# Transposing rows on TensorE instead of by DMA, and issuing score tiles in pairs, in a two-layer attention and MLP kernel

## Chip, cores and metric

The kernel runs on one core of a Trainium2 chip. The metric is the device time of one execution in microseconds (us); the time before is the median of three runs. TensorE (PE) has two clock levels, 1.2 and 2.4 GHz, and the profile shows which is granted. VectorE is called DVE, ScalarE ACT, GpSimd POOL and SyncE SP.

## What is computed

64 images of 36 patches are turned into 36 tokens and joined by 128 text tokens, each of 192 numbers. Then come one attention layer and one transformer block, with 12 heads of 16. The second half of the batch, in the block, mixes three widths; where three attention branches are summed, their scores are the same, and the kernel folds the mixture into the weights.

```
h = tok(x); h = concat([h, txt], axis=1)                  # 64 x 164 x 192
# layer A
a = layernorm(layernorm(h)); q, k, v = a @ W_qkv + b
q, k = layernorm per head(q), layernorm per head(k)
h = h + (softmax(q k^T / 4) v) @ W_proj + b_proj
# second layer, kinds L (first 32 images) and S (the others)
y = layernorm(h); y = y + attn(ln(y)); y = y + mlp(ln(y)); h = h + y
```

## The kernel before

A unit is a pair of images in one layer: 32 units of kind A, then 16 of kind L and 16 of kind S, 64 in all. All attention units go through one software pipeline. After them the MLP runs, 32 pairs, which the change does not touch. Tokens of a unit lie in three chunks c of 128 rows: text of the first image, text of the second, and the image tokens of both (rows 0 to 35 and 64 to 99).

Numbers of full precision are kept as two f16 parts. `x_norm` (DVE) makes xn, `x_high` (ACT) writes its upper parts to xa and `x_low` (POOL) the rests, 384 columns per chunk. xa has to be transposed into xt before it can be the stationary operand of `qk_product` (three chunks of six matmuls, the first adds the bias) and `v_product`. In the same way `o_norm` (DVE) makes on, `o_high` and `o_low` make os_, which becomes ou for `proj`. Before the change both transposes are DMAs, on SP's queue (`turn_x`, `turn_o`); xt and ou each have one buffer.

Between them q and k of all heads are transposed on PE (`k_transposes`, `q_transposes`, `shift_transposes`, each a set of twelve into one bank) and copied out. Scores are computed twice. `max_scores` fills banks SM with q k^T for the row maxima (`maxes`, DVE), whose negative goes into spare rows of q (`shift`); `exp_scores` fills banks SE with k q^T less the maximum, for `exps` (ACT). Each takes 12 tiles t = 0 to 11 of three heads: t = 4c + g. Tiles of even g read rows 0 to 63 of qT and kT, those of odd g rows 64 to 127, since two heads lie above each other:

```
h = 2 * HG * (g // 2) + g % 2
r = BLK * (h % 2)
```

A tile of chunks 0 and 1 is three matmuls of 64 rows and 164 columns, a tile of chunk 2 six, two per head. Even tiles use one bank of SM or SE, odd tiles the other.

Then `pv_text` and `pv_images` multiply the exps by v (with a column of ones, which gives the denominators), `o_copy` (ACT) brings the sums out, `o_transposes` (PE, f32) turn them, `o_norm` divides, and `adds` adds the projection to the residual.

In kind A alone there is a norm per head of q and k: `qk_square` (ACT), `head_sums` (DVE), `head_log` and `head_power` (ACT), `head_variance`, `head_refine` and `head_norm` (DVE), with `gain` and `head_shift` on POOL around it. `k_high`, `k_low`, `q_high` and `q_low` then split them. `tok` (PE) with `tok_copy` (ACT) makes the image tokens of A.

The order of each engine's work is written out by hand, in its `step(n, K)`: step n holds work of the units n - 1, n, n + 1 and n + 2 (K[-1] to K[2] are their kinds). Engines are tied by semaphores alone, and each works its list in order. Banks: TP (two) hold shift transposes, PV sums and PV transposes in turn; KQ, the same two banks as G0 and G1, hold the q/k products, the v products and the k and q transposes.

Of the kernel before, what the change touches and what calls it, by code (L numbers as in the profile page):

```python
# [13 lines left out]
IMG = 36  # L14
TXT = 128
# [15 lines left out]
C = 3  # L31
# [39 lines left out]
def build(nc, a):  # L71
    ctx = ExitStack()
    with ctx:
# [142 lines left out]
        s_xhi, s_xlo, s_xt = sem("x_hi"), sem("x_lo"), sems("xT_landed")  # L216
# [12 lines left out]
        s_ohi, s_olo, s_ou = sem("o_hi"), sem("o_lo"), sems("ou_landed")  # L229
# [112 lines left out]
        def _(sp):  # L342
# [55 lines left out]
            def turn_rows(src, dst, s_done):  # L398
                sp.dma_start_transpose(dst[:, :, :, :].rearrange("p c t n -> p (c t) n"),
                                       src[:, :, :].rearrange("p c n -> p (c n)")).then_inc(s_done, 16)  # L400

            def turn_x(n):
                if later(n, 1):

                    released(s_vmm, at(plus(n, -1), 2, 2))
                released(s_xlo, at(n, 2, 2))
                turn_rows(xa, xt, s_xt[par(n)])

            def turn_o(n):
                if later(n, 1):  # L410

                    released(s_ype, at(plus(n, -1), 2, 2))
                released(s_olo, at(n, 2, 2))
                turn_rows(os_, ou, s_ou[par(n)])

            def step(n, K):
                if K[2]:
                    load_unit(plus(n, 2), K[2])
                if K[-1]:
                    turn_o(plus(n, -1))  # L420
                if K[2]:
                    turn_x(plus(n, 2))
                if K[-1]:
                    store_unit(plus(n, -1), K[-1])
# [45 lines left out]
        def _(pool):  # L470
# [106 lines left out]
            def step(n, K):  # L577
                if K[1]:
                    gain(plus(n, 1), K[1])
                    head_shift(plus(n, 1), K[1])  # L580
                if K[-1]:
                    o_low(plus(n, -1))
                if K[2]:
                    power(plus(n, 2))
                if K[1]:
                    clear_shift(plus(n, 1))
                if K[2]:
                    x_low(plus(n, 2))
                if K[1]:
                    residual_norm(plus(n, 1), K[1])  # L590
                    residual(plus(n, 1), K[1])
# [67 lines left out]
        def _(act):  # L659
# [8 lines left out]
            def x_high(n):  # L668

                act.wait_ge(s_xn, at(n, C, C))  # L670
                if later(n, 1):

                    act.wait_ge(s_xt[1 - par(n)], at_parity(plus(n, -1), 16))
# [82 lines left out]

            def exps(n, tiles):
# [21 lines left out]
            def o_high(n):  # L779
                act.wait_ge(s_on, at(n, C, C))  # L780
                if later(n, 1):

                    act.wait_ge(s_ou[1 - par(n)], at_parity(plus(n, -1), 16))
                nc.scalar.activation(os_[:, :, 0:D], on[:, :, :], ACT.Copy).then_inc(s_ohi, 1)  # L784

            def step(n, K):
                if K[-1]:
                    exps(plus(n, -1), (8,))
# [937 lines left out]
```

## Time and profile before

| | |
|---|---|
| median of 3 runs | 2448.73 us (2441.76 to 2451.88) |
| profiled execution, own time | 2435.38 us |
| its span, first to last instruction | 2433.6 us |
| PE busy | 2109.0 us (87%), 25808 matmuls |
| DVE busy | 1651.8 us (68%) |
| ACT busy | 1317.9 us (54%) |
| POOL busy | 960.2 us (39%) |
| mean granted PE clock | 0.886 of full |

Busy time is the time in which an engine has an instruction in work; matmuls overlap each other, so PE's share says little about how fast it goes. The first 94 us or so prepare weights, then the attention units follow to about 1960 us, and the MLP fills the rest. Each unit's work is spread over four steps, so what a unit costs is the spacing of the same instruction in successive units.

### The profile page before, as it was taken

Reading aid. Unit: us, or ns where it says so; the run is one execution under the profiler, and the core shown is the slowest. Engines: PE = TensorE matmul, PEld = TensorE weight load, DVE = VectorE, ACT = ScalarE, POOL = GpSimd, SP = SyncE. Lnnn points to the kernel's source line nnn. Section 1 sums busy time; section 2 is a strip of 40 time slices with the busy share of each in tenths; the row PEclk is TensorE's granted clock in tenths of the full one; section 3 lists DMA queues with packets and bytes.
Section 4 is the critical chain, followed back from the end, with each engine's and each line's share of the span. In section 5 each row is a group of like instructions: output and inputs, shape, how many; then the busy total and the mean of one; then the engine's idle time right before and its main releaser. Section 6 shows DMA issues by size and latency. Waiting matters only on the chain. (4 is left out here: it accounts for less than half of the span.)

```text
span 2433.6 us, 69154 instructions
## 1 busy us (share of the span) xinstructions
PE 2109.0 (87%) x25808; PEld 1447.4 (59%) x25808; DVE 1651.8 (68%) x3831; ACT 1317.9 (54%) x2530; POOL 960.2 (39%) x954
## 2 busy tenths in 40 slices
PE   4389998999999998999999899999989677878888
PEld 3256565666666665655565566556555456667777
DVE  5667577777777777666565666656565366679998
ACT  0155466666666666555454555545454343457776
POOL 1234344434443344232222333322232155567775
PEclk9889699999999999888797888878787688999999
DMA  2011111221112111221111111211111112211110
GB/s 87 20 31 41 41 39 39 47 50 39 39 44 54 39 39 44 50 42 43 39 39 39 42 47 46 46 39 39 39 39 34 38 55 58 62 56 46 50 41 26
DMA packets 208133, 106.20 MB, mean 44 GB/s; under 512 B 158240, under 2 KB 195104, under 8 KB 207904
## 3 DMA queue, kind: packets, MB, share of 16 engines
q1 hardware_dynamic: 208032, 104.82, 17.2%
q8 instruction: 68, 1.11, 0.2%
q14 instruction: 33, 0.27, 0.0%
HBM read 40.09 MB, written 26.94 MB: 28 GB/s over the span
## 5 line engine op out<-in xcount | busy, mean ns | idle before, releaser
L1106 DVE TENSOR_REDUCE negmax<-bank 128x3 f32<-128x492 f32 (+1 forms) x768 | 499.6, 667 | 338.7 <-PE bank L1408 338.4
L765 ACT ACTIVATE probs<-bank 128x492 f32<-128x492 f32 (+1 forms) x768 | 430.0, 578 | 259.2 <-PE bank L1408 258.7
L1408 PE MATMUL bank<-qT,kT 64*128 64x164 f16 (+3 forms) x3072 | 367.1, 260 | 45.6 <-DVE qT L1099 41.7
L1408 PE MATMUL bank<-kT,qT 64*128 64x164 f16 (+3 forms) x3072 | 338.1, 247 | 4.4 <-DVE negmax L1106 3.5
L1408 PEld LDWEIGHTS bank<-qT,kT 64*128 64x128 f16 (+3 forms) x3072 | 181.5, 104 | 163.4 <-issue 81.9
L1408 PEld LDWEIGHTS bank<-kT,qT 64*128 64x128 f16 (+3 forms) x3072 | 167.8, 100 | 159.3 <-issue 88.3
L1630 PE MATMUL bank<-w_fc,probs 128*128 128x192 f16 (+5 forms) x3456 | 232.3, 226 | 29.0 <-DVE outb L1240 15.3
L1630 PEld LDWEIGHTS bank<-w_fc,probs 128*128 128x128 f16 (+1 forms) x3456 | 216.9, 104 | 46.4 <-DVE outb L1240 16.2
L556 POOL TENSOR_TENSOR os_<-on,os_ 128x192 f16<-128x192 f32 x64 | 35.2, 550 | 530.4 <-ACT os_ L784 530.4
L859 ACT ACTIVATE gT<-bank,b_fc 128x328 f32<-128x328 f32 x384 | 183.8, 536 | 97.9 <-PE bank L1609 76.2
L682 ACT ACTIVATE qk<-bank 128x384 f32<-128x384 f32 x192 | 94.1, 490 | 216.8 <-PE bank L1322 216.8
L1362 PE MATMUL bank<-idh,qs 128*128 128x128 f16 x1536 | 137.7, 229 | 83.3 <-DVE qs L1118 83.1
L542 POOL TENSOR_TENSOR qk<-qk,gains 128x1152 f32<-128x1152 f32 x32 | 84.7, 2647 | 298.0 <-ACT sq L704 298.0
L1142 DVE SCALAR_TENSOR_TENSOR outb<-bank,resb 128x192 f32<-128x192 f32 x192 | 62.7, 354 | 157.8 <-PE bank L1322 157.7
L1362 PEld LDWEIGHTS bank<-idh,qs 128*128 128x128 f16 x1536 | 91.7, 101 | 122.9 <-DVE qs L1118 60.2
L1099 DVE COPY qT<-bank 128x984 f16<-128x984 f16 x192 | 127.3, 663 | 51.8 <-PE bank L1365 51.8
L1439 PE MATMUL bank<-probs,v 128*32 128x164 f32 x3072 | 156.7, 325 | 0.4 <-ACT probs L765 0.4
L1322 PE MATMUL bank<-w_qkv_A,xt 128*128 128x384 f16 (+1 forms) x960 | 153.3, 296 | 0.0
L1249 DVE TENSOR_TENSOR probs<-gT,probs 128x328 f16<-128x328 f32 x128 | 100.7, 787 | 64.0 <-ACT probs L869 60.4
L635 POOL TENSOR_TENSOR probs<-gT,probs 128x328 f16<-128x328 f32 x128 | 115.4, 909 | 48.9 <-ACT probs L869 48.9
L519 POOL TENSOR_SCALAR resb<-hin,mv,rstd 128x192 f32<-128x192 f32 x96 | 95.7, 1007 | 90.0 <-DVE outb L1142 63.5
L504 POOL TENSOR_TENSOR rstd<-ve,neghalf 128x6 f32<-128x6 f32 x64 | 85.6, 1338 | 90.2 <-DVE ve L1027 90.2
(209 smaller groups left out, 4211.0 us busy)
## 6 DMA issues: line engine op xcount, KB each, us to landing
h_scratch<-outb SPq DMA_DIRECT2D x32, 288.0 KB, 2.2
hin<-h_scratch SPq DMA_DIRECT2D x32, 288.0 KB, 2.7
x_scratch<-outb SPq DMA_DIRECT2D x32, 288.0 KB, 2.1
hin<-in_txt SPq DMA_DIRECT2D x32, 192.0 KB, 2.4
oT<-x_scratch SPq DMA_DIRECT2D x32, 192.0 KB
qk<-h_scratch SPq DMA_DIRECT2D x32, 192.0 KB
out<-outb SPq DMA_DIRECT2D x32, 192.0 KB
patches<-in_patches SPq DMA_DIRECT2D x32, 100.0 KB, 2.1
```

The lines of the kernel that those rows point to most:

```text
L519: nc.gpsimd.tensor_scalar(resb[u][:, c, :], hin[u][:, c, :], mv[u][:, c, 0:1], rstd[u][:, 1, c:c + 1], ALU.subtract, ALU.mult).then_inc(s_ ...
L635: nc.gpsimd.tensor_tensor(gL[b][:, 1, :], gF[i % 2][:, 1, :], gH[b][:, 1, :], ALU.subtract).then_inc(m_lp, 1)
L765: nc.scalar.activation(probs[0:rows, c, heads_of(g), :], SE[t % 2][0:rows, 0:HG * SEQ].rearrange("p (h s) -> p h s", h=HG), ACT.Exp).then_ ...
L859: nc.scalar.activation(gF[i % 2][:, j, :], bank[j][:, 0:TOK], ACT.Gelu, bias=b_fc1[:, row, t:t + 1], scale=1.0 / WS).then_inc(m_g, 1)
L1099: V.tensor_copy(dst[par(n)][:, :, SEQ * b:SEQ * (b + 1)], heads_of_bank(src[b])).then_inc(s_done[b], 1)
L1106: V.tensor_reduce(out=negmax[par(n)][0:rows, c, heads_of(g)], in_=SM[t % 2][0:rows, 0:HG * SEQ].rearrange("p (h s) -> p h s", h=HG), op=AL ...
L1249: V.tensor_tensor(gL[b][:, 0, :], gF[i % 2][:, 0, :], gH[b][:, 0, :], ALU.subtract).then_inc(m_ld, 1)
L1322: last = mm(out, lhs[:, t, :], w[:, slot, cols], start=i == 0 and bias is None, stop=i == 4)
L1362: tr(half(bank_to)[:, t * SEQ:t * SEQ + TXT], src[:, H * b + 2 * t:H * b + 2 * t + 2, :].rearrange("p a k -> p (a k)"), idh[:, :])
L1408: last = mm(bank_of[t % 2][q:q + m, cols], lhs[r:r + BLK, h // 2, o:o + m], rhs[r:r + BLK, h // 2, SEQ * b:SEQ * (b + 1)], start=True, sto ...
L1439: last = mm(TP[b][q:q + 32, g * SEQ:(g + 1) * SEQ], v1[u][:, b, h, :], probs[:, b, h, :], start=g == 0, stop=False, tile_position=(0, q), ...
L1630: last = mm(yacc[c][0:r, 0:ch], g[b][:, j, c * P:c * P + r], w[:, slot, t, :], start=i == 0 and j == 0 and g is gH and slot == 0, stop=i = ...
```

## The change

- `turn_x`, `turn_o` and their DMAs go from SP. `x_transposes` (PE) writes nine 128 x 128 transposes of xa into KQ: chunks 0 and 1 in the first bank, chunk 2 in the second; `ou_transposes` does so for os_ into TP. `rows_copy` (ACT) copies each bank to xt or ou, so two copies each.
- `score_pair` takes the place of `score_tile`: tiles 2j and 2j + 1 are issued with their matmuls in turn, one on the lower and one on the upper 64 rows. It waits until both banks are free; the first tile's semaphore is set by its own last matmul.
- Every engine's `step` is written in a new order.

```
-            def turn_rows(src, dst, s_done):
-                sp.dma_start_transpose(dst[:, :, :, :].rearrange("p c t n -> p (c t) n"),
-                                       src[:, :, :].rearrange("p c n -> p (c n)")).then_inc(s_done, 16)
...
+            def rows_copy(n, dst, src, s_pe, s_done, s_read, i):
+
+                c0, cn = ((0, 2), (2, 1))[i]
+                if later(n, 1):
+
+                    act.wait_ge(s_read, at(plus(n, -1), 2, 2))
+                act.wait_ge(s_pe[i], at(n, 1, 1))
+                nc.scalar.activation(dst[:, c0:c0 + cn, :, :].rearrange("p c t n -> p (c t n)"),
+                                     half(src[i])[:, 0:3 * cn * P], ACT.Copy).then_inc(s_done[i], 1)
...
+            def transposes_rows(src, bank_to, i):
+                for m, c in enumerate(((0, 1), (2,))[i]):
+                    for t in range(3):
+                        last = tr(half(bank_to)[:, (3 * m + t) * P:(3 * m + t + 1) * P],
+                                  src[:, c, t * P:(t + 1) * P], idh[:, :])
+                return last
+
+            def x_transposes(n, i):
+                pe.wait_ge(s_xlo, at(n, 2, 2))
+                if later(n, 1):
+
+                    pe.wait_ge(s_qt[i], at(plus(n, -1), 1, 1))
+                transposes_rows(xa, KQ[i], i).then_inc(s_xtpe[i], 1)
+
+            def ou_transposes(n, i):
+
+                pe.wait_ge(s_olo, at(n, 2, 2))
+                transposes_rows(os_, TP[i], i).then_inc(s_oupe[i], 1)
...
-                    pe.wait_ge(s_on, at(plus(n, -1), C, C - b))
+                    pe.wait_ge(s_ou[b], at(plus(n, -1), 1, 1))
...
+            def score_pair(n, j, bank_of, lhs, rhs, s_done):
+
+
+                c, g = divmod(2 * j, NHG)
                 for i in range(HG):
...
+                    for t in range(2):
+                        h = heads_of(g + t).start + 2 * i
+                        r = BLK * (h % 2)
...
+                        if i == HG - 1:
+                            last.then_inc(s_done[t], 1)
...
+                if j or later(n, 1):
+
+                    for s in s_mx:
+                        pe.wait_ge(s, at(n, TILES // 2, j))
```

The new orders, as far as the prediction speaks of them. DVE, at the end of a step of kind A (negmax is written by the maxes, hvar by the head sums, on by the o norm, and `qk<-qk,hrstd` is head_norm). Before:

```order
L1099 COPY qT<-bank 128x6x164
L1106 TENSOR_REDUCE negmax<-bank 128x3 x6
L1106 TENSOR_REDUCE negmax<-bank 100x3
L1045 TENSOR_REDUCE hvar<-sq 128x72
L1106 TENSOR_REDUCE negmax<-bank 100x3
L1052 SCALAR_TENSOR_TENSOR hve<-hvar,epsilon 128x72
L1061 SCALAR_TENSOR_TENSOR newton<-hrstd 128x72
L1065 TENSOR_TENSOR newton<-newton,hve 128x72
L1067 SCALAR_TENSOR_TENSOR hrstd<-newton,hrstd 128x72
L1106 TENSOR_REDUCE negmax<-bank 100x3
L1076 TENSOR_TENSOR qk<-qk,hrstd 128x1152
```

And of the change, at the same place:

```order
L1120 RECIPROCAL rden<-bank 128x12
L1125 TENSOR_TENSOR on<-bank,rden 128x192
L1032 TENSOR_REDUCE hvar<-sq 128x72
L1103 TENSOR_REDUCE negmax<-bank 100x3 x2
L1039 SCALAR_TENSOR_TENSOR hve<-hvar,epsilon 128x72
L1048 SCALAR_TENSOR_TENSOR newton<-hrstd 128x72
L1052 TENSOR_TENSOR newton<-newton,hve 128x72
L1054 SCALAR_TENSOR_TENSOR hrstd<-newton,hrstd 128x72
L1063 TENSOR_TENSOR qk<-qk,hrstd 128x1152
L1103 TENSOR_REDUCE negmax<-bank 100x3 x2
```

The o norms, which opened the next step before, now stand ahead of the head sums (the last of the three is shown), and of the four maxes of chunk 2 two follow the sums and two stand behind head_norm; the shift is next in both.

PE, from the last image PV products on, in kind A (`probs,v` are the PV products, `kT,qT` max tiles, `b_row` and `w_qkv` a q/k product of 384 columns or a v product of 192, `idf,oT` the PV transposes). Before:

```order
L1439 MATMUL bank<-probs,v_1 32x164 x4
L1463 MATMUL bank<-probs,v_1 32x164 x24
L1408 MATMUL bank<-kT,qT 100x164
L1408 MATMUL bank<-kT,qT 36x164
L1408 MATMUL bank<-kT,qT 64x164
L1408 MATMUL bank<-kT,qT 36x164
L1408 MATMUL bank<-kT,qT 64x164
L1408 MATMUL bank<-kT,qT 36x164
L1320 MATMUL bank<-b_row_A,both_rows 128x192
L1322 MATMUL bank<-w_qkv_A,xt 128x192 x5
L1320 MATMUL bank<-b_row_A,both_rows 128x192
L1322 MATMUL bank<-w_qkv_A,xt 128x192 x5
```

And of the change:

```order
L1448 MATMUL bank<-probs,v_1 32x164 x4
L1472 MATMUL bank<-probs,v_1 32x164 x24
L1416 MATMUL bank<-kT,qT 128x164 x6
L1311 MATMUL bank<-b_row_A,both_rows 128x384
L1313 MATMUL bank<-w_qkv_A,xt 128x384 x5
L1483 MATMUL bank<-idf,oT 128x128 x9
L1416 MATMUL bank<-kT,qT 100x164
L1416 MATMUL bank<-kT,qT 36x164
L1416 MATMUL bank<-kT,qT 100x164
```

Behind the image PV products there was a single chunk 2 max tile (tile 10) and then the v products. Now tiles 6 and 7 follow, the q/k product of chunk 2, all nine PV transposes and tiles 8 and 9; tiles 10 and 11 come behind the v products.

PE again, where the projection stands (`idh,ks` are k transposes, `qT,kT` exp tiles, `w_prj` the projection). Before:

```order
L1362 MATMUL bank<-idh,ks 128x128 x6
L1365 MATMUL bank<-idh,ks 128x36 x6
L1408 MATMUL bank<-qT,kT 128x164 x3
L1480 REGISTER_ALU
L1483 REGISTER_ALU
L1322 MATMUL bank<-w_prj_A,ou 128x192 x10
L1408 MATMUL bank<-qT,kT 128x164 x3
L1322 MATMUL bank<-w_prj_A,ou 128x192 x5
L1408 MATMUL bank<-qT,kT 128x164 x3
```

And of the change:

```order
L1313 MATMUL bank<-w_prj_A,ou 128x192 x10
L1416 MATMUL bank<-qT,kT 128x164 x6
L1349 MATMUL bank<-idh,ks 128x128 x6
L1352 MATMUL bank<-idh,ks 128x36 x6
L1379 REGISTER_ALU
L1349 MATMUL bank<-idh,ks 128x128 x6
L1352 MATMUL bank<-idh,ks 128x36 x6
L1416 MATMUL bank<-qT,kT 128x164 x6
L1313 MATMUL bank<-w_prj_A,ou 128x192 x5
```

The first ten projection matmuls have moved ahead of the first exp pair, and both sets of k transposes stand between them and the last five.

## Rows read from the trace of the kernel before

**Rows 1.** Windows: length, busy PE, PEld, DVE, ACT, POOL (x count), clock, DMA, GB/s.

```profile
94.00:976.00 882.00, 797.05 (x10064) 522.99 (x10064) 643.53 (x1466) 522.92 (x958) 352.13 (x284) 0.91 0.18 42
976.00:1863.00 887.00, 812.85 (x10046) 527.81 (x10044) 537.42 (x1271) 467.22 (x837) 271.24 (x308) 0.83 0.18 42
```

**Rows 2.** Tile xt, then SP in order of time: start us, us, what.

```profile
L399 SPq DMA_TRANSPOSE xt<-xa x64: 1242/1288/2322, 94.1 to 1863.4; - x64
...
675.86 1.24 SPq L399 DMA_TRANSPOSE xt<-xa  x1
...
730.50 1.28 SPq L399 DMA_TRANSPOSE xt<-xa  x1
...
976.18 2.11 SPq L399 DMA_TRANSPOSE xt<-xa  x1
...
1197.65 1.29 SPq L399 DMA_TRANSPOSE xt<-xa  x1
...
1231.97 1.30 SPq L399 DMA_TRANSPOSE xt<-xa  x1
```

**Rows 3.** Windows inside a unit of A and of L; columns as in rows 1.

```profile
728.40:731.70 3.30, 3.30 (x20) 2.35 (x21) 1.25 (x4) 1.57 (x3) 1.42 (x2) 0.51 0.00 1
...
1250.80:1254.00 3.20, 1.50 (x25) 1.10 (x24) 3.05 (x15) 2.20 (x4) 1.43 (x3) 0.98 0.00 0
1254.00:1260.60 6.60, 6.00 (x50) 4.33 (x51) 4.09 (x9) 4.37 (x7) 3.03 (x4) 0.50 0.31 60
1192.40:1216.20 23.80, 22.87 (x171) 12.92 (x172) 10.49 (x21) 10.30 (x17) 7.57 (x9) 0.50 0.20 50
```

**Rows 4.** Order of time: ends of front and back, in A and in L.

```profile
699.86 1.04 ACT L765 ACTIVATE probs<-bank 128x492 f32<-128x492 f32 x2
...
716.65 1.37 PE L1463 MATMUL bank<-probs,v 36*32 36x164 f32 x48
...
1245.78 1.37 PE L1463 MATMUL bank<-probs,v 36*32 36x164 f32 x48
...
1255.57 1.04 ACT L765 ACTIVATE probs<-bank 128x492 f32<-128x492 f32 x2
```

**Rows 5.** Order of time, PE blocks in L, the fourth at low clock; transposes' group.

```profile
1234.34 0.37 PE L1408 MATMUL bank<-qT,kT 64*128 64x164 f16 x3
...
1235.78 0.43 PE L1408 MATMUL bank<-kT,qT 64*128 64x164 f16 x6
...
1239.07 0.59 PE L1408 MATMUL bank<-qT,kT 64*100 64x164 f16 x6
...
1257.77 1.78 PE L1322 MATMUL bank<-w_prj_L,ou 128*128 128x192 f16 x10
...
L1362 PE MATMUL bank<-idh,qs 128*128 128x128 f16 x1536 | 137.7, 229 | 83.3 <-DVE qs L1118 83.1
```

**Rows 6.** Groups by form in layer A: busy us, mean ns | idle before.

```profile
L1106 DVE TENSOR_REDUCE negmax<-bank 100x3 f32<-100x492 f32 x88 | 58.6, 666 | 3.5 <-PE bank L1408 3.5
...
L1076 DVE TENSOR_TENSOR qk<-qk,hrstd 128x1152 f32<-128x1152 f32 x22 | 29.7, 1348 | 0.0
L1045 DVE TENSOR_REDUCE hvar<-sq 128x72 f32<-128x1152 f32 x22 | 29.5, 1343 | 0.0
...
L1128 DVE TENSOR_TENSOR on<-bank,rden 128x192 f32<-128x192 f32 x66 | 23.6, 357 | 3.3
...
L1123 DVE RECIPROCAL rden<-bank 128x12 f32<-128x12 f32 x66 | 14.7, 223 | 0.0
...
L765 ACT ACTIVATE probs<-bank 128x492 f32<-128x492 f32 x176 | 99.9, 582 | 61.9 <-PE bank L1408 61.9
...
L746 ACT ACTIVATE qs<-qk 128x1152 f16<-128x1152 f32 x22 | 25.4, 1155 | 0.0
...
L755 ACT ACTIVATE kT<-bank 128x984 f16<-128x984 f16 x22 | 21.7, 985 | 0.0
...
L551 POOL TENSOR_TENSOR qk<-qk,shifts 128x1152 f32<-128x1152 f32 x22 | 57.8, 2626 | 61.1 <-DVE qk L1076 61.1
```

## What the change is predicted to do

> **What bounds the kernel now.** I read the stages first, then the spacing of the units, then one unit in order of time, then the granted clock inside it. The attention part runs from the 94th to about the 1960th microsecond, 64 units; the 32 units of layer A and the 32 of the second layer (L and S) have windows of their own [rows 1]. The reader is to see that VectorE (DVE) works 644 us in one and 537 us in the other, and that this buys nothing: the x transposes are issued 27.3 us apart in A where nothing disturbs them ((730.50 - 675.86) / 2), on the mean (976.2 - 94.1) / 32 = 27.6 us in A and (1863.4 - 976.2) / 31 = 28.6 us in L and S [rows 2]. So in L and S something else takes the time that the head norms leave free, and that is the clock of TensorE (PE): 0.91 of full in A, 0.83 behind it [rows 1]. In A the low level (1.2 GHz) is granted once a unit, for 3.3 us. In L it is granted twice as long, 6.6 us, behind a stretch of 3.2 us in which PE has 25 small matmuls, mostly transposes. Now and then it lasts 24 us, with PE busy 22.9 of 23.8 [rows 3], and such a unit takes 1232.0 - 1197.7 = 34.3 us [rows 2], 7.0 over the usual.
>
> I cut a unit in two at the end of the image PV products, called P. The **front** goes from P to the first exp of the next unit: normalise PV rows, last maxes, shift, transposes. The **back** goes from there to P: exps, PV, next unit's maxes. In A the back is 718.0 - 699.9 = 18.2 us, the front the other 9.1; in L the front is 1255.6 - 1247.2 = 8.4 and the back 18.9 [rows 4]. In the back PE is the engine that others wait for. At full clock throughout, half of the low stretch would go: 27.3 - 1.7 = 25.6 us in A, 27.3 - 3.2 = 24.1 in L.
>
> **The change, part by part.**
>
> *DMA transposes go.* They lie on SP's queue, and behind each stood the load and the store of that step; those now wait only for their own releases. Neither was late, so I count nothing. The chain of o_low, DMA, proj ran beside shift transposes and first exps; the new one (below) must fit the same gap.
>
> *Eighteen PE transposes per unit come.* The kind costs 137.7 us / 1536 = 0.09 us each over the span [rows 5], 1.6 us per unit; back to back, like the twelve of one head set, less, so 1.1 to 1.6; I take 1.3. About 0.8 of it is for x and falls in the back, the rest in the front, where PE is idle.
>
> *Four bank copies on ScalarE (ACT) come*, of 768 and 384 columns twice. A copy of 984 f16 columns takes 0.985 us [rows 6]: 0.8 and 0.45, so 2.5 us per unit. Those of x lie between the exps, in the back; those of ou in the front, ahead of k_high and q_high.
>
> *Score tiles in pairs.* One tile of three matmuls shows 0.37 us, two tiles on different halves issued together 0.43, one image tile of six 0.59 [rows 5]. A pair saves 2 x 0.37 - 0.43 = 0.31; no row has an image pair: between 0.59 (second half free) and 1.18 (no gain); I take 0.70, since mixed halves are nearest to it, a gain of 0.48. Eight and four pairs give 4.4 us; about 1.0 is had already where the old order has neighbours on both halves. That leaves 3.4.
>
> The Trainium skill, "TensorEngine Tiling (Array Packing)", section Key Properties, says that a change of tiling mode drains TensorE; half as many blocks of 64 rows would mean half as many drains. The 0.06 us between one tile and two already holds this, so my sum by rule and by row is the same and I add nothing.
>
> *Order, the back.* Old back at full clock in A: 18.2 - 1.7 = 16.5. Out of it go the q/k product of chunk 2 (six matmuls of 384 columns; ten of 192 take 1.78 at low clock, 0.178 each, which is a 384 column one at full clock, so 1.1), four max tiles (2 x 0.37 + 2 x 0.59 = 1.9), ten projection matmuls (0.9) and about 2.1 of the pairing; 0.8 of transposes comes in: 11.3 for PE. But ACT then has twelve exps at 0.58 (7.0), the qT and kT copies (2.0), x_high and the qk copy (0.65 + 0.45 by their 576 and 384 columns), the x copies 1.25 [rows 6]: 11.3 to the last exp, with PE level with it, and after it the rest of PV, 1.37 for the images and 0.5 ahead of them [rows 4]. **Back: 13.0**, ACT and PE bound together.
>
> *Order, the front.* After P, PE now has the chunk 2 product and the PV transposes (1.1 + 0.3 + 0.5), DVE three reciprocal and multiply pairs at 0.58 [rows 6]: 3.7. Maxes of tiles 6 and 7 lie beside that; tiles 8 and 9 follow, then 10 and 11. In L that is 1.3 more reductions in the chain than before, and the projection stands ahead of the first exp pair, 0.9: 8.4 + 1.3 + 0.9 - 0.1 = **10.5 in L**.
> In A the head chain joins the same queue. The second square is ready at 1.1 + 0.3 + 0.5 + 1.2 = 3.1 after P, hidden by the o norms, then DVE does the sums (1.34), tiles 9 and 8 (1.33), four small steps at 0.22 (0.9) and head_norm (1.35): 8.6. In the old order the sums and refinement lay ahead of P or at it. Then GpSimd (POOL) head_shift 2.63 and ACT k_high and q_high at 1.155, with the first exp queued behind q_high: **13.6 in A** [rows 6]. The waits that the change adds (shift transposes on the ou copies, these on o_low) end near 9 to 10.5 after P with tok behind them, so they are covered in A by DVE's shift at about 10.8, in L by a few tenths only (7.8 against 8.1); were the cover gone each 0.1 us there is 3 us in all.
>
> So at full clock A would take 26.6 (25.6 before) and L and S 23.5 (24.1 before).
>
> *The clock.* In A PE has only one image pair, nine transposes and tok between 5 and 11 us after P, longer than the gap behind which the clock falls now [rows 3]. The ten projection matmuls, the first exp pair and the k transposes would then run at 1.2 GHz, in the chain: 0.9 + 0.2 + 0.8 = 1.9, so 28.5. In L the gap is 5.8 to 9.1 and ends in the projection: 1.9 and some tenths later on, 2.2, so 25.7. For the long low stretches I add 0.8 per unit in L and S; today they cost 28.6 - 27.3 = 1.3. That is 26.5.
>
> **Sum:** A 32 x (28.5 - 27.6) = +29 us; L and S 32 x (26.5 - 28.6) = -67 us; together -38. The profiled execution took 2435.4 us (span 2433.6); less 38 it is 2397. The median of the runs, 2448.7, is 13 above it, so I predict 2411.
>
> A rule on this: the Trainium skill, "TensorE: Matmul & The Clock Gate", Part 4, says transposes don't count as work that lifts the clock. The fall behind the gap full of transposes agrees [rows 3]. By that rule the change puts 18 matmuls of no worth to the clock where the DMA did them.
>
> **The rivals.**
> 1. *Forecast*, A pays and L and S gain: 2375 to 2437, chance 0.42.
> 2. *The clock stays low, slower.* Today ten and five projection matmuls stand near each other behind the k transposes, and the clock rises after them [rows 3, 5]. In the new order 24 k transposes and an exp pair part them. If the low level is then kept until the q/k products in one unit of three, each costs 7.0 us [rows 2]: A 32/3 x 7.0 = 75, L and S a third instead of the 6 in 32 that 1.3 per unit amounts to, +33: 2411 + 108 = 2519. It decides from about 5 more such units on (38 / 7.0). For it: PE was busy 0.96 in such a stretch and the clock did not rise. Against: pairs fill both halves. Chance 0.27. The transposes rule of the Trainium skill just named speaks for this case; the case itself rests on the rows.
> 3. *The two layers cancel.* A front another 0.6 longer and the L front 0.6: +38, so 2449, 2437 to 2461. Chance 0.15.
> 4. *The clock holds.* If the projection ends the gap early in L and S, and pairs keep PE counted as busy, they take 24.3 and A 27.3: 32 x (-4.3 - 0.3) = -147, 2302. Chance 0.16.
>
> A measurement of this kernel can tell about 0.5% (12 us) from no change. Cases 1 (nearly all) and 4 are faster, 0.56; 3 and edges of 1 and 2 the same, 0.16; 2 is slower, 0.28. The likeliest case alone is 2375 to 2437; the range takes in most of 2 and 4: 2320 to 2520.
>
> **What would show it.** Right: x product blocks 28 to 29 us apart in A and 25 to 27 in L; ACT exps start 13 to 14 us behind the image PV in A; head_shift and q_high wait for DVE; an image pair at 0.6 to 0.8; DVE idle in A gathered ahead of tiles 6 and 7. Wrong: a clock mean under 0.8 in L (rival 2) or over 0.95 (rival 4), an image pair near 1.2, or a first exp in A sooner than 12 us behind P.

## The result and the profile after

After: 2422.9 us, median of 4 runs (2420.2 to 2424.0). Before, on the same chip: 2445.8 (2441.8 to 2451.9). The ratio is 0.990, 95% interval 0.988 to 0.993: about 23 us faster, 12 us above the forecast of 2411. The profiled execution took 2420.2 (span 2417.0) against 2435.4.

The page's head, its row of the clock and the two rows of DMA follow: busy us, share, instructions; then tenths in 40 slices.

```profile
span 2417.0 us, 71883 instructions
PE 2036.3 (84%) x26960; PEld 1442.2 (60%) x26960; DVE 1675.4 (69%) x3831; ACT 1443.5 (60%) x2786; POOL 991.8 (41%) x954
PEclk9888888888888888889999999999999679899999
DMA  2000000000000000000000000000000012221110
```

These windows stand against [rows 1], with the same columns:

```profile
94.00:976.00 882.00, 742.95 (x9813) 502.94 (x9813) 631.88 (x1342) 540.81 (x998) 338.19 (x258) 0.85 0.06 19
976.00:1863.00 887.00, 805.63 (x11633) 550.70 (x11633) 582.45 (x1411) 579.35 (x1065) 320.87 (x337) 0.92 0.07 23
```

The first window holds less of the work than before: 1342 instructions of DVE for 1466. The second holds more, 1411 for 1271. The clock has changed sides, 0.91 to 0.85 in A and 0.83 to 0.92 behind it.

The x product has a tile of weights for each layer, so the time of its first matmul dates each layer. Here are the groups of before and of after; behind xcount stand the shortest, median and longest one in ns, and when the first and the last began.

```profile
L1322 PE MATMUL bank<-w_qkv_A,xt x960: 245/325/528, 97.8 to 966.9; 128*128 128x384 f16 x96, 128*128 128x192 f16 x96
L1322 PE MATMUL bank<-w_qkv_L,xt x480: 245/286/528, 982.3 to 1421.1; 128*128 128x384 f16 x80, 128*128 128x192 f16 x80
L1322 PE MATMUL bank<-w_qkv_S,xt x480: 245/286/528, 1436.2 to 1881.7; 128*128 128x384 f16 x80, 128*128 128x192 f16 x80
```

```profile
L1313 PE MATMUL bank<-w_qkv_A,xt x960: 246/286/528, 96.1 to 1039.5; 128*128 128x384 f16 x96, 128*128 128x192 f16 x96
L1313 PE MATMUL bank<-w_qkv_L,xt x480: 246/286/326, 1059.4 to 1452.8; 128*128 128x384 f16 x80, 128*128 128x192 f16 x80
L1313 PE MATMUL bank<-w_qkv_S,xt x480: 246/286/326, 1467.8 to 1865.8; 128*128 128x384 f16 x80, 128*128 128x192 f16 x80
```

The unit of A is (first of L - first of A) / 32, that of L (first of S - first of L) / 16. A went from 27.64 to (1059.4 - 96.1) / 32 = 30.10 us, L from 28.37 to 25.52. So A lost 32 x 2.46 = 79 us and 32 units at L's gain of 2.85 brought 91. That is 12 of the 15 us between the two profiled executions. The change is two large effects of opposite sign. The forecast had that, with 28.5 and 26.5 us a unit.

One unit of A of the kernel after, in order of time (start, busy us, what; in brackets the wait). P is the end of the image PV products, 669.11.

```profile
667.74 1.37 PE L1472 MATMUL bank<-probs,v 36*32 36x164 f32 x48
...
669.46 1.25 DVE L1103 TENSOR_REDUCE negmax<-bank 128x3 f32<-128x492 f32 x2 [3.31 <-PE bank L1416]
...
672.03 0.96 PE L1416 MATMUL bank<-kT,qT 64*100 64x164 f16 x12
...
675.83 0.91 POOL L536 TENSOR_TENSOR os_<-on,os_ 128x384 f16<-128x384 f32 x1
675.99 0.83 DVE L1054 SCALAR_TENSOR_TENSOR hrstd<-newton,hrstd 128x72 f32<-128x72 f32 x1
...
678.30 2.62 POOL L529 TENSOR_TENSOR qk<-qk,shifts 128x1152 f32<-128x1152 f32 x1 [1.56 <-DVE qk L1063]
678.65 1.60 PE L1325 MATMUL bank<-tokw,patches 128*100 128x192 f32 x4 [1.17 <-ACT ou L743]
679.48 1.61 DVE L1113 TENSOR_TENSOR qs<-negmax 128x36 f16<-128x36 f32 x1
...
682.02 1.15 ACT L725 ACTIVATE qs<-qk 128x1152 f16<-128x1152 f32 x1
...
683.60 1.78 PE L1313 MATMUL bank<-w_prj_A,ou 128*128 128x192 f16 x10
685.31 0.59 PE L1416 MATMUL bank<-qT,kT 64*128 64x164 f16 x6
...
686.05 1.05 ACT L754 ACTIVATE probs<-bank 128x492 f32<-128x492 f32 x2 [2.89 <-PE bank L1416]
```

The front is 686.05 - 669.11 = 16.9 us, 9.1 in [rows 4]. The exps wait 2.89 for PE, although q_high had ended at 683.2: ACT is not last, the chain over the DVE shift is. The shift's first operation (L1113, 128x36) starts at 679.48 and ends at 681.09, 0.17 behind GpSimd's head shift. The same stretch by windows:

```profile
669.10:678.20 9.10, 6.73 (x74) 4.61 (x72) 8.26 (x17) 5.53 (x13) 4.35 (x3) 0.98 0.00 0
678.20:688.40 10.20, 8.50 (x76) 6.15 (x77) 8.09 (x22) 4.94 (x9) 4.60 (x3) 0.51 0.00 0
688.40:699.80 11.40, 11.26 (x202) 7.16 (x202) 5.85 (x11) 8.49 (x16) 2.78 (x3) 1.00 0.16 52
...
1227.60:1230.90 3.30, 3.30 (x33) 2.48 (x32) 2.71 (x10) 1.37 (x2) 1.99 (x2) 0.50 0.00 0
1231.00:1252.00 21.00, 19.73 (x308) 13.15 (x304) 12.55 (x27) 14.01 (x28) 7.23 (x8) 1.00 0.08 28
...
1315.93:1340.48 24.55, 22.21 (x345) 15.20 (x343) 16.54 (x43) 16.84 (x32) 9.22 (x11) 1.00 0.07 24
```

At the end of this front of A the clock is at its lower level for 10.2 us, against 3.3 once a unit before [rows 3]; in about a third of the units it is 6.8 us. In L, the next two rows, it is 3.4 us in most units now where it was 6.6, and the spells of 24 us have gone: the x products of L had a longest one of 528 ns before and have 326 now, so none runs at the lower level. The last row is one of two units of L in which the clock never falls: the same instruction comes 24.55 us apart.

### The profile page after: what moved, and what is told of

It is laid out like the page before. It is cut to its first block, busy times and chain, and to the rows that moved or that the text cites. A ratio compares the mean times of both kernels' runs of the same rounds, so it can differ in the third digit from the quotient of the medians.

```text
span 2417.0 us, 71883 instructions
## 1 busy us (share of the span) xinstructions
PE 2036.3 (84%) x26960; PEld 1442.2 (60%) x26960; DVE 1675.4 (69%) x3831; ACT 1443.5 (60%) x2786; POOL 991.8 (41%) x954
## 4 chain that ended last, share of the span: by engine, by line
PE 60%; DVE 18%; issue 10%; POOL 6%; ACT 4%; DMA 1%; DVEq 0%; ACTq 0%; SPq 0%; POOLq 0%
PE bank L1416 14%; PE bank L1313 13%; PE bank L1349 8%; PE bank L1448 6%; DVE negmax L1103 5%; PE bank L1472 4%; PE bank L1352 3%; PE bank L1623 3%; DVE qs L1113 3%; PE bank L1483 2%; PE bank L1311 2%; PE bank L1360 2%; POOL resb L603 2%; ACT probs L754 2%; DVE hvar L1032 2%
## 5 line engine op out<-in xcount | busy, mean ns | idle before, releaser
L1103 DVE TENSOR_REDUCE negmax<-bank 128x3 f32<-128x492 f32 (+1 forms) x768 | 477.9, 664 | 394.2 <-PE bank L1416 394.2
L754 ACT ACTIVATE probs<-bank 128x492 f32<-128x492 f32 (+1 forms) x768 | 405.7, 585 | 231.3 <-PE bank L1416 227.8
L1416 PE MATMUL bank<-qT,kT 64*128 64x164 f16 (+3 forms) x3072 | 236.0, 251 | 17.3 <-ACT probs L754 14.0
L1416 PE MATMUL bank<-kT,qT 64*128 64x164 f16 (+3 forms) x3072 | 227.4, 241 | 24.9 <-DVE negmax L1103 24.1
L1349 PE MATMUL bank<-idh,qs 128*128 128x128 f16 x1536 | 157.2, 251 | 99.2 <-DVE qs L1115 96.0
L1416 PEld LDWEIGHTS bank<-kT,qT 64*128 64x128 f16 (+3 forms) x3072 | 117.1, 98 | 134.4 <-issue 71.2
L1349 PEld LDWEIGHTS bank<-idh,qs 128*128 128x128 f16 x1536 | 111.4, 112 | 131.9 <-DVE qs L1115 116.8
L1416 PEld LDWEIGHTS bank<-qT,kT 64*128 64x128 f16 (+3 forms) x3072 | 126.7, 101 | 94.7 <-issue 52.2
L534 POOL TENSOR_TENSOR xa<-xn,xa 128x192 f16<-128x192 f32 x64 | 35.3, 551 | 285.2 <-ACT xa L653 285.2
L743 ACT ACTIVATE ou<-bank 128x768 f16<-128x768 f16 (+1 forms) x128 | 76.3, 648 | 100.7 <-PE bank L1360 100.7
```

What stands on the lines that cost most here:

```text
L754: nc.scalar.activation(probs[0:rows, c, heads_of(g), :], SE[t % 2][0:rows, 0:HG * SEQ].rearrange("p (h s) -> p h s", h=HG), ACT.Exp).then_ ...
L1103: V.tensor_reduce(out=negmax[par(n)][0:rows, c, heads_of(g)], in_=SM[t % 2][0:rows, 0:HG * SEQ].rearrange("p (h s) -> p h s", h=HG), op=AL ...
L1349: tr(half(bank_to)[:, t * SEQ:t * SEQ + TXT], src[:, H * b + 2 * t:H * b + 2 * t + 2, :].rearrange("p a k -> p (a k)"), idh[:, :])
L1416: last = mm(bank_of[t][q:q + m, cols], lhs[r:r + BLK, h // 2, o:o + m], rhs[r:r + BLK, h // 2, SEQ * b:SEQ * (b + 1)], start=True, stop=True)
```

## The experiments

The times are medians; the ratio is a 95% interval, against runs of the kernel before made beside each kernel, which differ from set to set by up to 10 us. "A" and "L" are unit times from the first x products, and the clock is the mean granted one, both of the profiled execution.

| kernel | us | ratio to before | A | L | clock |
|---|---|---|---|---|---|
| before (medians of the five sets of runs) | 2436 to 2446 | 1 | 27.64 | 28.37 | 0.886 |
| after | 2422.9 | 0.988 to 0.993 | 30.10 | 25.52 | 0.894 |
| after, no alternation | 2404.5 | 0.983 to 0.993 | 30.43 | 24.82 | 0.927 |
| after, exp pair first | 2408.8 | 0.985 to 0.995 | 29.77 | 25.81 | 0.898 |
| after, fillers | 2326.1 | 0.950 to 0.960 | 28.36 | 24.52 | 0.967 |
| after, head chain early | 2434.6 | 0.997 to 1.002 | 30.46 | 25.73 | 0.897 |
| before, fillers in one gap | 2529.8 | 1.028 to 1.042 | 30.78 | 28.73 | 0.863 |
| after, fillers, no alternation | 2345.4 | 0.955 to 0.966 | 28.63 | 24.66 | 0.974 |
| after, fillers, halves | 2327.2 | 0.948 to 0.959 | 28.36 | 24.52 | 0.970 |
| after, fillers, head chain early | 2392.5 | 0.974 to 0.985 | 30.37 | 24.53 | 0.932 |
| before, fillers in both gaps | 2319.5 | 0.948 to 0.962 | 26.58 | 25.88 | 0.971 |
| after, fillers, DMA transposes | 2452.0 | 1.003 to 1.010 | 30.61 | 26.43 | 0.928 |
| after, fillers, halves, head shift waits | 2323.6 | 0.948 to 0.961 | 28.21 | 24.52 | 0.966 |
| the same, exps ahead of q_high | 2357.4 | 0.964 to 0.972 | 29.37 | 24.53 | 0.967 |

**1. Without alternation.** The tiles of a pair follow each other.

```diff
-                for i in range(HG):
-                    for t in range(2):
+                for t in range(2):
+                    for i in range(HG):
```

> The changed kernel, with the matmuls of a score pair not in turn: all of the even tile, then all of the odd one, behind the same waits. Theory (the pair is worth its 0.31 us because two blocks on different halves stand next to each other, not because they alternate): nothing to 5 us, a pair of chunk 0 or 1 at 0.39 to 0.45 us as in the old order's one such pair (0.43). Rival (alternation itself gives the overlap): pairs at 0.60 and more, twelve pairs a unit 0.2 to 0.4 longer, and where PE sets the back, 1.5 us per unit, about 100 us slower.

By the medians it was faster, 2404 for 2423, but the ratios to before (0.988 and 0.990) have intervals that overlap, so a gain in the whole is not shown; that it would be up to 5 us slower did not come true either. A chunk pair still shows 0.39 us, an image pair 1.10 (first row) against 0.96 above:

```profile
1202.87 1.10 PE L1416 MATMUL bank<-kT,qT 64*100 64x164 f16 x12
...
1100.00:1380.00 280.00, 258.99 (x3821) 177.51 (x3819) 186.37 (x461) 190.77 (x349) 102.77 (x112) 0.99 0.07 24
```

So alternation is worth 0.14 us in an image pair and nothing in a chunk pair; what pays there, it seems, is that neighbours stand on different halves. The clock in the L window is 0.99. With the same work in the slower order TensorE stayed at the higher level in nearly all of L, and there that was worth more than the pairs: 24.82 us a unit for 25.52. A, where the low stretch stayed, took 0.33 longer. Why this order keeps the clock up was not found. The Trainium skill, "TensorE: Matmul & The Clock Gate", section "Why this matters for your kernels", says that the loop nest decides whether matmuls stay warm; this run agrees.

**2. The first exp pair ahead of the projection.**

```diff
-                    proj(plus(n, -1), K[-1], K[0], K[1], (0, 1))
-                if K[0]:
                     exp_scores(plus(n, 0), 0)
+                if K[-1]:
+                    proj(plus(n, -1), K[-1], K[0], K[1], (0, 1))
```

> The changed kernel, with the first exp pair ahead of the ten projection matmuls on PE. The prediction put the projection, 0.9 us and 1.8 at low clock, into the chain to the first exp. Theory: the first exp starts 1.6 us sooner after the end of the PV products in A (15.3 instead of 16.9) and 1.0 to 1.7 in L and S; 64 units x 1.0 to 1.5 = 60 to 100 us faster than the changed kernel's 2423, if the clock pattern stays. Rival (q_high on ACT, which ends 683.17 in the unit looked at, and k transposes behind take the wait over): 0 to 30 us faster.

14 us less by the medians, within what the rival allowed, but A fell by only 0.33 and L rose by 0.29. The projection's place is not what the front of A pays for.

**3. Fillers.** Six matmuls of 384 columns into the idle exp banks behind the ou transposes, six more in A behind the patch product. They add work and no result.

```diff
+            def keep_busy(count):
+                for i in range(count):
+                    mm(SE[i % 2][:, 0:2 * D], idh[:, :], w_qkv["A"][:, 0, 0:2 * D], start=True, stop=True)
...
                     ou_transposes(plus(n, -1), 1)
+                    keep_busy(6)
                 if K[2]:
                     tok(plus(n, 2), K[2])
+                if K[2] == "A" and K[-1]:
+                    keep_busy(6)
```

> The changed kernel, with matmuls of no use (identity by a weight, 384 columns, into the idle exp banks) in PE's gap in the front: six behind the ou transposes in every unit, six more behind tok in A. They change no output. Theory (the gap makes the clock fall, and the low clock then costs 1.9 us in A and up to 2.2 in L): mean clock in A over 0.93 instead of 0.84, in L near 1.0 instead of 0.93; A 30.1 to 27.5 to 28.5 us per unit, L and S to 24.6; 80 to 110 us faster than 2423. Rival (the low clock lies in slack, ACT and DVE set the pace): clock up, time within 15 us. Second rival: the clock is decided elsewhere and stays.

This is 97 us less than after, within the theory's 80 to 110, by matmuls whose result nobody reads. The whole front of A runs at full clock, with PE busy 12.4 of 15.3:

```profile
608.90:624.20 15.30, 12.44 (x137) 8.62 (x134) 14.20 (x32) 8.50 (x17) 8.57 (x6) 1.00 0.00 0
```

The same front in order of time; its P is 608.94:

```profile
607.74 1.20 PE L1477 MATMUL bank<-probs,v 36*32 36x164 f32 x44
...
619.32 1.61 DVE L1113 TENSOR_TENSOR qs<-negmax 128x36 f16<-128x36 f32 x1
...
621.85 1.15 ACT L725 ACTIVATE qs<-qk 128x1152 f16<-128x1152 f32 x1
...
623.64 0.39 PE L1421 MATMUL bank<-qT,kT 64*128 64x164 f16 x6
...
624.17 1.05 ACT L754 ACTIVATE probs<-bank 128x492 f32<-128x492 f32 x2 [1.17 <-PE bank L1421]
```

So the low clock cost 1.7 us a unit in A and 1.0 in L, 32 x 2.7 = 88 us, if the fillers themselves cost nothing. For L this is shown: with fillers a unit takes 24.52, and without them, in the units whose clock did not fall, 24.55. A front of 624.17 - 608.94 = 15.2 us is left at full clock, and its exps wait 1.17 for PE behind a shift of 1.61.

**4. The head chain earlier.** In A the chunk 2 product goes ahead of the image PV on PE, its copy and square ahead of o_copy on ACT, and on DVE the sums ahead of maxes 6 and 7, refinement and norm ahead of maxes 8 and 9.

```diff
+                if K[2] == "A":
+                    qk_product(plus(n, 2), K[2], 2)
                 if K[0]:
                     pv_images(plus(n, 0))
```

> The changed kernel, with the head norm chain of A taken out of the queue behind the PV products: q/k product of chunk 2, its copy and the square ahead of the image PV products, head sums between the maxes of tiles 5 and 6, the rest of the norm ahead of tiles 8 and 9. L and S as they are. Theory (in A the front is long since the sums, the norm and POOL's head_shift stand in line behind P, at 3.7, 6.0 and 8.6 us): first exp 12 to 14 us after P instead of 16.9, 1.1 us more in the back, A 27.5 to 28.5 instead of 30.1 us per unit, 50 to 90 us faster than 2423. Rival (the length of the A front is the clock's and the projection's): A within 0.6 us per unit of before, 0 to 20 us.

No gain: it was 12 us slower than after, and the intervals of the ratios are apart. In the unit below P is 709.14. Head shift started earlier, 7.6 behind P for 9.2, and the o lows ended where they did, 7.7 behind P. But the last pair of max tiles now waited 1.96 for the maxes that had moved behind head_norm, and behind it in PE's order stand the ou transposes and the patch product: this began 11.3 behind P for 9.5, at low clock. The exps of that unit waited 1.38 for PE:

```profile
717.26 0.96 PE L1420 MATMUL bank<-kT,qT 64*100 64x164 f16 x12 [1.96 <-DVE negmax L1106]
...
719.08 1.19 ACT L743 ACTIVATE ou<-bank 128x768 f16<-128x768 f16 x2 [3.41 <-PE bank L1364]
...
720.41 1.57 PE L1329 MATMUL bank<-tokw,patches 128*100 128x192 f32 x4 [1.11 <-ACT ou L743]
...
725.83 1.05 ACT L754 ACTIVATE probs<-bank 128x492 f32<-128x492 f32 x2 [1.38 <-PE bank L1420]
```

**5 and 9. Fillers in the kernel before.** Does the change gain anything once the clock is out of it? The fifth run puts six fillers behind the PV row transposes and six behind the patch product; the ninth adds the last line below, four in the gap behind the shift transposes.

```diff
                     o_transposes(plus(n, -1), 2)
+                    keep_busy(6)
                 if K[2]:
                     tok(plus(n, 2), K[2])
+                if K[2] == "A" and K[-1]:
+                    keep_busy(6)
...
                 if K[0]:
                     shift_transposes(plus(n, 0), 0, None)
                     shift_transposes(plus(n, 0), 1, K[2])
+                    keep_busy(4)
```

> The kernel before with the six filler matmuls behind the last PV row transposes and, in A, six more behind the patch product. Theory 'the clock is what L and S paid': A then takes 26 us a unit (27.6 less half of a low stretch of 3.4), L and S 24.1 to 24.6, as without a low stretch; together some 32 x 1.5 + 32 x 4.2 = 180 us less, 2250 to 2270, and so faster than the changed kernel with the same fillers (2326): the change by itself would then lose 60 us or more once the clock is out of it. Rival 'the fillers cost here': the gap in the kernel before is 3.2 to 3.5 us, six fillers fill 1.1 (full clock) to 2.1 of it (low clock) and may delay the shift transposes; then the clock rises little and the time is 2400 to 2450. A second rival: clock as in the first theory, but pairs and order do gain, so it lands above 2326.

> The kernel before with six filler matmuls behind the last PV row transposes, six behind the patch product in A, and now four more between the shift transposes and the first exp tile, where TensorE still waited 0.9 us when only the first gap was filled (that kernel took 2530: A had 10.2 us of low clock per unit). Theory 'only an unbroken run keeps the clock': with both gaps filled the low stretches go, A takes 26 to 27 and L and S, where the projection has been seen waiting for the DMA transpose of ou at 26.98 us a unit with 3.4 us of low clock, 26 to 27: 2350 to 2390. That would be the kernel before without the clock, and the changed one with fillers (2326) would be better by what the change itself gives. Rival 'transposes next to transposes pull it down whatever fills the gaps': the clock falls in the k transposes as before, 2480 to 2540.

The fifth run failed its theory and both rivals: 2530, slower than before. With four matmuls more the ninth takes 2319.5, 210 us less, under the theory's 2350 to 2390; that the changed kernel with fillers would still be the better did not come true. The two windows at the same place of a unit of A, first of the fifth run and then of the ninth:

```profile
658.60:664.20 5.60, 4.49 (x48) 3.17 (x45) 5.38 (x16) 3.69 (x6) 4.27 (x4) 1.00 0.01 3
664.20:674.40 10.20, 10.13 (x96) 6.75 (x96) 3.98 (x9) 5.49 (x10) 3.21 (x5) 0.51 0.48 115
```

```profile
614.40:620.00 5.60, 5.24 (x52) 3.47 (x49) 5.38 (x17) 3.68 (x6) 4.27 (x4) 1.00 0.01 3
620.00:630.20 10.20, 9.86 (x138) 6.68 (x138) 6.96 (x14) 6.94 (x13) 3.23 (x5) 1.00 0.48 115
```

The first pair of windows differs by the four fillers in a wait of 0.9 us. Behind them the same 10.2 us run at 0.51 or at 1.00, and hold 96 or 138 matmuls. Why one gap filled alone made it worse than none is not explained: the low stretch of A grew from 3.3 to 10.2 us in most units, and some had longer ones.

With the fillers the kernel before is level with the changed one (ratios to before 0.948 to 0.962 and 0.950 to 0.960). Its units are 26.58 and 25.88, against 28.36 and 24.52. Out of the clock, then, the change costs 1.8 us a unit in A and gives 1.4 in L and S, 32 x 0.4 = 14 us against it, and 7 by the medians. By the same reckoning the clock took 32 x (1.06 + 2.49) = 114 us before and 88 after, and the difference of 26, less the 14, is the 12 us found above. This counts the fillers as free. In the changed kernel that is shown for L; in A, and in the kernel before, no unit without fillers and without a low stretch is there to compare. What in the change gives the 1.4 in L was not taken apart either: neither the pairing of tiles as such nor the new orders were undone by themselves.

**6. Fillers, no alternation** (edits 1 and 3).

> The changed kernel with the fillers, and the tiles of a pair issued one behind the other instead of matmul by matmul. If halves working together are worth what the pair durations say (0.00 per chunk pair, 0.13 per image pair: 0.5 us per unit, part of it hidden): 2326 + 64 x 0.3 = 2345, with 2326 to 2360 as bounds. Rival: leaving out the alternation was faster without the fillers (2404 against 2423) because of the clock alone; with the clock at full in both, that gain is gone, so not under 2320. If it is under 2315, alternation itself costs something that the pair durations don't show.

19 us slower than with alternation by the medians, with intervals that just overlap. The unit times say less, 0.27 in A and 0.14 in L, 13 us in all; four image pairs at 0.14 could give 0.56. In L the clock is full in both, so there, at an equal clock, alternation helps a little.

**7. Fillers, head norm and head shift in halves, k first.**

```diff
-                nc.gpsimd.tensor_tensor(qk[:, :, :, :], ... ALU.add).then_inc(s_qkb, 1)
+                for a in (1, 0):
+                    pool.wait_ge(s_qkn, at(n, 2, 2 - a))
+                    nc.gpsimd.tensor_tensor(qk[:, a, :, :], ... ALU.add).then_inc(s_qkb, 1)
```

> The changed kernel with the fillers, and head norm and head shift in A done in two halves, k first. Theory 'the head chain and GpSimd's long op hold the front of A': k_high can start about 2.0 us sooner, q_high about 1.2, and the first operation of the DVE shift no longer waits for the end of an op of 2.6 us (1.61 us now); the first exps come 1.0 to 1.3 us sooner, 32 x 1.2 = 38 us: 2288, 2280 to 2300. Rival 'the chain of ou holds it': os_ lows, transposes, ou copies, patch product and shift transposes end where they do now, so the gain is under 10 us: 2316 to 2330.

No gain, as the rival said. P is 607.98 here.

```profile
618.73 1.16 ACT L716 ACTIVATE ks<-qk 128x1152 f16<-128x1152 f32 x1
...
623.21 1.05 ACT L755 ACTIVATE probs<-bank 128x492 f32<-128x492 f32 x2 [2.23 <-PE bank L1425]
```

k_high started 10.8 behind P for 11.8 in run 3, and q_high also 1.1 sooner. The exps did not: they started 15.2 behind P as before and waited 2.23 for PE, which had waited for a shift still of 1.54. So it was the shift and not the chain of ou that held the front.

**8. Fillers and the early head chain** (edits 3 and 4).

> The changed kernel with the fillers and with the chunk 2 product of A ahead of the image PV, so that the head sums and refinement come sooner. Without the fillers it gained nothing (2434.6 against 2422.9). Theory 'the low clock took the gain': with the fillers the front of A is 1 to 2 us shorter: 2326 - 32 x 1.5 = 2278, 2260 to 2300. Rival 'the ou chain takes over whatever the clock does': ou copies and the patch product end at the same place behind the image PV, so 2320 to 2345.

Slower than the fillers alone, and slower than theory and rival allowed: A is 30.37 with the clock at its lower level for 6.8 us in nearly every unit, L unchanged.

```profile
651.20:657.90 6.70, 5.64 (x39) 3.84 (x37) 4.76 (x8) 2.01 (x4) 5.08 (x3) 0.50 0.00 0
```

In this unit the clock falls at 651.2, and the first fillers begin at 656.5: they stand behind the place where it falls. What the new order gives at full clock was not measured.

**10. Fillers, with the transposes by DMA again.** Pairs and order stay; the 18 PE transposes and four copies go.

```diff
-                    ou_transposes(plus(n, -1), 0)
-                    ou_transposes(plus(n, -1), 1)
...
+                if K[-1]:
+                    turn_o(plus(n, -1))
+                if K[2]:
+                    turn_x(plus(n, 2))
```

> The changed kernel with the fillers, x and output rows transposed by DMA again, pairs and order kept: one part of the change undone, at (if the fillers still work) full clock. Theory 'the order gives the gain, the transposes cost about what they save': A saves the wait of shift transposes on the ou copies and 2.5 us of ACT copies, L and S pay where the projection waits for a DMA transpose of 3.3 us: from os_ lows to projection 3.3 + 0.4 against 2.6 now (0.7 transposes, 1.2 copies, hops). In L the projection then comes 1 us later: +0.5 to +1.0 a unit, A -0.5 to +0.5: 2326 + 32 x 0.7 = 2348, 2315 to 2370. Rival 'the DMA was what held L and S': 24.5 goes back to 26 or more, 2326 + 32 x 2 = 2390 or above. Rival 'ACT is the bound of the back': without 2.5 us of copies per unit A and L gain 1 us each: 2265.

126 us slower than the kernel of run 3, A by 2.25 a unit and L by 1.91. The first rival, 2390 or above, was right, and more so: A was to stay within 0.5. In L the x product, now nearer to its transpose in the order, waits for it; the last line below is the group of the x products' first matmuls over the 16 units of L, with 15.0 us of idle time before them.

```profile
1209.65 1.30 SPq L399 DMA_TRANSPOSE xt<-xa  x1
...
1212.92 0.34 PE L1327 MATMUL bank<-b_row_L,both_rows 128*128 128x384 f16 x1 [0.85 <-DMA xt<-xa]
...
L1327 PE MATMUL bank<-b_row_L,both_rows 128*128 128x384 f16 x48 | 17.8, 371 | 15.0 <-DMA xt<-xa 15.0
```

So 15.0 / 16 = 0.9 of L's 1.91 us is this wait, and the rest goes with the clock (0.928 here for 0.967). For A the parts stay open.

**11. Halves, and the head shift waits for the DVE shift.**

```diff
                     pool.wait_ge(s_qkn, at(n, 2, 2 - a))
+                    if a and later(n, 1):
+                        pool.wait_ge(s_ml, at(plus(n, -1), 1, 1))
```

> The kernel with fillers and with head norm and shift in halves (2327), and GpSimd's head shift made to wait for the DVE shift of the unit before it. Theory 'the DVE shift takes 1.54 to 1.61 us only since GpSimd's long operation runs beside it': its first operation falls to 0.32, the shift transposes come 1.2 us sooner and then q_high is the last: exps 0.4 to 0.8 us sooner, 32 x 0.6 = 19 us, 2300 to 2315. Rival 'the operation is slow for a reason of its own' (strided f16 output): it stays at 1.5 and the time goes up by the later head shift, 0 to 1 us a unit: 2327 to 2360.

The groups of the shift's first operation in A, of run 7 and of this one:

```profile
L1117 DVE TENSOR_TENSOR qs<-negmax 128x36 f16<-128x36 f32 x21 | 32.3, 1540 | 2.2
```

```profile
L1119 DVE TENSOR_TENSOR qs<-negmax 128x36 f16<-128x36 f32 x21 | 6.8, 322 | 2.2
```

1540 ns became 322 with the same operation at the same place, GpSimd being idle beside it. That mechanism is shown; the gain forecast from it was not had (3.6 us, within the error): the later head shift makes q_high the last, and it ends as the first exps start. A unit of L of this run, at full clock, has a front of 1211.87 - 1200.60 = 11.3 us and so a back of 24.5 - 11.3 = 13.2:

```profile
1199.23 1.37 PE L1483 MATMUL bank<-probs,v 36*32 36x164 f32 x48
...
1211.87 1.05 ACT L757 ACTIVATE probs<-bank 128x492 f32<-128x492 f32 x2 [1.08 <-PE bank L1427]
```

**12. The same, with the first exps ahead of q_high in A** (ACT's order alone).

> The kernel with fillers, halves and the waiting head shift (2323.6), and in A the exps of the first pair ahead of q_high on ScalarE. There the pair stands ready at 620.15 while q_high ends at 621.26 behind k_high. Theory 'q_high is now the last wait of the front': exps start at 620.2 instead of 621.3; q_high ends 1.0 later and with it the q transposes (623.13, now ready at 622.2 and so 0.2 late); gain 0.8 to 1.0 us in each of 32 units: 2323.6 - 29 = 2295, 2290 to 2305. Rival 'the q path takes over': the low half of q, its transposes, the qT copy and maximum tile 0 come 0.5 to 1.0 later and the back of A gives the gain back: 2315 to 2330.

34 us slower, with A at 29.37 for 28.21. It is the rival's mechanism at more than its price of 2315 to 2330: q_high late, then DVE's low half of q, and behind that in DVE's queue the copy of kT, for which PE waits.

```profile
615.19 0.76 DVE L1085 SCALAR_TENSOR_TENSOR qs<-qk,qs 128x576 f16<-128x576 f32 x1 [2.08 <-ACT qs L728]
...
616.14 0.66 DVE L1096 COPY kT<-bank 128x984 f16<-128x984 f16 x1
...
616.95 0.50 PE L1359 MATMUL bank<-idh,qs 128*128 128x128 f16 x6 [1.53 <-DVE kT L1096]
```

## Why the prediction was right, and where only the sum was

The sign, the two opposite effects and the time are near; the terms are not as near as their sum. A took 1.6 us a unit more than the 28.5 forecast, 51 us, and L 1.0 less than the 26.5, about 32 us over L and S: that these errors stood against each other is luck. So is part of the last step: the profiled execution gained 15 us for the 38 forecast, and the 13 us that I added for the median of the kernel before are 3 in the kernel after (2422.9 - 2420.2).

**Before at full clock: the step that failed.** "Half of the low stretch would go" gave 25.6 in A and 24.1 in L. Run 9 has 26.58 and 25.88, and the units of L there are 25.5 to 25.6 apart but for the first. So an ordinary unit of 27.3 lost 0.7 us by 3.3 of the lower level in A and 1.8 by 6.6 in L. The low level costs less than half its length, or the fillers of that kernel themselves cost the difference; there this stays open. In the changed kernel it does not: its units of L at full clock take 24.55 without fillers and 24.52 with them, for 23.5 forecast. The change was forecast to gain 0.6 a unit in L at equal clock and gained 1.4; in A it was to cost 1.0 and cost 1.8.

**The front of A: mis-sized, 15.2 for 13.6 at full clock.** The head chain itself ended near its forecast: q_high at 14.0 behind P for 13.6. In it two refinement steps took 0.46 and 0.83 for 0.22 beside GpSimd's o lows, 0.85 us more, of which other steps gave back half. But q_high was not the last, as the prediction had it. The exps waited for the chain over the shift, 1.2 us longer: I had its waits "covered in A by DVE's shift at about 10.8" and gave the shift itself no price, where its first operation takes 1.61 us while GpSimd's head shift runs, for 0.32 alone. Run 11 shows that cause, and that without it q_high is the last, at 15.2. The Trainium skill, "GPSIMD Engine Reference", section Specifications, says that GpSimd contends for SBUF with DVE instructions that read two inputs there. L1113 is one, and the trace agrees. It does not for every such operation: L1048 reads two inputs too and took 0.23 beside an o low.

**The clock in A: mis-sized.** I had 1.9 us a unit for the low level. It was granted for up to 10.2 us and cost 30.10 - 28.36 = 1.7, but the old one cost 1.06, its few long spells included, and not the 1.7 assumed in the 25.6.

**L and S: 25.5 for 26.5.** At full clock 24.52 for 23.5, the front 11.3 for 10.5 and the back 13.2 for 13.0. (The terms of that back add up to 11.3 + 1.37 + 0.5 = 13.2, not 13.0.) The clock then took 1.0, not 3.0: the 0.8 for long stretches did not come, and the projection at low level costs the chain less than its 2.2.

**The pairs.** A chunk pair behaved as priced, 0.39 for 0.43. An image pair shows 0.93 to 0.96 for 0.70: a gain of 0.2 over two tiles, not 0.48, so four of them cost 1.0 us a unit more than in the sum. Copies (0.86 and 0.49 for 0.8 and 0.45) were right.

**The rivals.** The clock did not stay low in one unit of three (the second), and it did not hold (the fourth), yet run 3 shows that the fourth's prize was there: 2326 against its 2302. Both halves of the third came, at full clock: fronts of 15.2 for 13.6 and of 11.3 for 10.5. Its time of 2437 to 2461 did not, since the clock took 2 us a unit less in L and S than forecast. As for the rule on transposes: with 18 more of them a unit the clock fell in A and rose in L and S, so their number alone does not tell which.

## What to carry to other kernels

Price an order twice, once at the lower level of TensorE's clock and once at the higher, and measure both orders with the gaps of TensorE filled: only then does the comparison tell about the order. Here a change that gains 23 us is level with its predecessor once both are filled, and 6 to 16 worthless matmuls a unit, in the right gaps, were worth 97 and 121 us, four to five times the change. Where a small two-input operation of VectorE is on the path, look what GpSimd runs beside it.

## What was not expected of the hardware

- Fillers in one of two gaps made the kernel before 88 us slower, in both gaps 121 us faster. An edit that fills a part of TensorE's idle time can go either way; these runs do not show why.
- A DVE operation on 36 columns took 1.61 us when it met a GpSimd operation of 2.62 us over 1152 columns, and 0.32 without; it ended 0.17 us behind that operation.
- Issuing twelve image matmuls alternately on both halves took 0.96 us, one tile behind the other 1.10; chunk pairs showed 0.39 either way.
- The lowest median of the study is that of the kernel before the change with fillers in both gaps: 2319.5 us, 5% below it and level with runs 3, 7 and 11.
